# Group numbers loaded at two times, weights centered on VectorE, group biases moved behind the first projection

## The edit

GpSimd loads the group numbers of units 0 and 1 at the start and those of units 2 and 3 between its two expert sums. The weights to be centered come in the early block in the layout in which they are used; VectorE sums their rows, subtracts the mean in place, and spreads the centering matrix into the state tile, which GpSimd did before. TensorE's SMALL shrinks to BIAS (group biases only), into another PSUM tile and behind PROJ.0; its bias addition on VectorE goes behind the second rotation, and the first scores wait for it. The orders of all three engines are changed. Of the dummy matmuls in front of the fold there are nine before and after; the new constant HOLD is used nowhere.

```diff
-WARM = 9
+WARM, HOLD = 9, 0
...
-EARLY = [("ident", CH), ("center", D), ("wvT", 2 * D), ("w_out", HID), ("b_out", 1), ("decay", 4), ("b_sh", NL),
-         ("expert_ids", 1), ("wqk", 2 * D)]
+EARLY = [("ident", CH), ("center", D), ("decay", 4), ("b_sh", NL), ("expert_ids", 1), ("b_col", 1), ("wqk", 2 * D),
+         ("wv", D), ("w_outT", D), ("b_row", D)]
 LATE = [("mask", CH), ("w_in", HID), ("b_in", 1), ("wsh", NL * HID)]
 
 
...
-PE_ORDER = parse("""TOKA.0 TOKB.0 TOKA.1 SMALL.0 TOKB.1 PROJ.0 TOKA.2 PROJ.1 TQK.0 TOKB.2 STATE.0 SC.0 TQK.1 RC.0 PROJ.2 SC.1
-    INN.0 TOKA.3 STATE.1 VAR.0 TOKB.3 RC.1 STATE.2 INN.1 PROJ.3 IN.0 TQK.2 VAR.1 L0.0 SC.2 RC.2 STATE.3 INN.2
-    TQK.3 T0.0 IN.1 VAR.2 L1.0 L0.1 SC.3 T1.0 T0.1 IN.2 RC.3 OUT.0 INN.3 L1.1 VAR.3 VAR2.0 L0.2 T1.1 IN.3
-    T0.2 OUT.1 L0.3 L1.2 T0.3 VAR2.1 T1.2 L1.3 OUT.2 T1.3 VAR2.2 OUT.3 VAR2.3""")
-DVE_ORDER = parse("""QT.0 SMALLD.0 SUM.1 ROPER.0 ROPEA.0 ROPER.1 ROPEA.1 SUM.2 ST.0 MASK.0 ROPER.2 ROPEA.2 MASK.1 ST.1 ST.2
-    MUL.0 ROPER.3 ROPEA.3 MASK.2 MUL.1 ST.3 R0.0 MUL.2 MASK.3 R1.0 R0.1 RES.0 MUL.3 R1.1 R0.2 RES.1 FIN.0
-    R0.3 R1.2 FIN.1 RES.2 R1.3 RES.3 FIN.2 FIN.3""")
-ACT_ORDER = parse("""YA.0 Y.0 KT.0 WVC.0 Y.1 V.0 QKT.0 Y.2 V.1 QKT.1 HC.0 V.2 SQ.0 LN.0 Y.3 EXP.0 HC.1 SQ.1 RIN.0 QKT.2 V.3
-    LN.1 EXP.1 Z0.0 HC.2 SQ.2 QKT.3 RIN.1 LN.2 EXP.2 Z1.0 Z0.1 RIN.2 HC.3 SQ.3 SQ2.0 Z1.1 LN.3 EXP.3 LN2.0
-    Z0.2 EXP2.0 RIN.3 Z0.3 SQ2.1 Z1.2 LN2.1 EXP2.1 Z1.3 SQ2.2 LN2.2 EXP2.2 SQ2.3 LN2.3 EXP2.3""")
+PE_ORDER = parse("""TOKA.0 TOKB.0 TOKA.1 PROJ.0 TOKB.1 BIAS.0 TQK.0 STATE.0 PROJ.1 TOKA.2 RC.0 TOKB.2 TQK.1 SC.0 PROJ.2
+    STATE.1 INN.0 TOKA.3 VAR.0 TQK.2 SC.1 RC.1 TOKB.3 INN.1 STATE.2 IN.0 PROJ.3 VAR.1 SC.2 L0.0 RC.2 STATE.3
+    INN.2 T0.0 TQK.3 IN.1 VAR.2 L1.0 L0.1 SC.3 T1.0 T0.1 IN.2 RC.3 OUT.0 INN.3 L1.1 VAR.3 VAR2.0 L0.2 T1.1
+    IN.3 T0.2 OUT.1 L0.3 L1.2 T0.3 VAR2.1 T1.2 L1.3 OUT.2 T1.3 VAR2.2 OUT.3 VAR2.3""")
+DVE_ORDER = parse("""QT.0 ROPER.0 ROPEA.0 SUM.1 ST.0 ROPER.1 ROPEA.1 BIASD.0 SUM.2 MASK.0 ROPER.2 ROPEA.2 ST.1 MASK.1 MUL.0
+    ST.2 ROPER.3 ROPEA.3 MASK.2 MUL.1 ST.3 R0.0 MUL.2 MASK.3 R1.0 R0.1 RES.0 MUL.3 R1.1 R0.2 RES.1 FIN.0 R0.3
+    R1.2 FIN.1 RES.2 R1.3 RES.3 FIN.2 FIN.3""")
+ACT_ORDER = parse("""YA.0 Y.0 KT.0 Y.1 V.0 QKT.0 V.1 Y.2 QKT.1 HC.0 SQ.0 V.2 LN.0 QKT.2 EXP.0 Y.3 HC.1 SQ.1 RIN.0 LN.1 EXP.1
+    V.3 Z0.0 HC.2 SQ.2 QKT.3 RIN.1 LN.2 EXP.2 Z1.0 Z0.1 RIN.2 HC.3 SQ.3 SQ2.0 Z1.1 LN.3 EXP.3 LN2.0 Z0.2
+    EXP2.0 RIN.3 Z0.3 SQ2.1 Z1.2 LN2.1 EXP2.1 Z1.3 SQ2.2 LN2.2 EXP2.2 SQ2.3 LN2.3 EXP2.3""")
...
-        w_qkv = early_sb[:, early_w - 2 * D:early_w + D]
-        w_vc = early_sb[:, early_w:early_w + D]
+        w_qkv = early_sb[:, early_at["wqk"][0]:early_at["wv"][1]]
+        wo_c = const("w_outT")
+        uncentered = early_sb[:, early_at["wv"][0]:early_at["b_row"][1]].rearrange("p (k d) -> p k d", k=3)
 
         weff = sb("weff", [128, TQ * 2, OG * OS])
         qy = sb("qy", [128, NU, UC, B, CH])
...
-        setup_ps = ring_bank[:, 1, :]
-        wvc_ps, woc_ps, boc_ps = setup_ps[:, 0:D], setup_ps[:, D:2 * D], setup_ps[:, 2 * D:2 * D + 1]
-        bias_ps = setup_ps[:, 3 * D:3 * D + NL * NG].rearrange("p (l g) -> p l g", l=NL)
+        bias_ps = pair_ps[:, 0, 0:NL * NG].rearrange("p (l g) -> p l g", l=NL)
...
             ids = [[pool.alloc_register(f"pool_expert{u}_{i}") for i in range(POOL_G)] for u in range(NU)]
+
+            def load_ids(u):
+                pool.load(ids[u], route_sb[0:1, u * UG + DMA_G:(u + 1) * UG])
+
             pool.wait_ge(route_in, 16)
-            for u in range(NU):
-                pool.load(ids[u], route_sb[0:1, u * UG + DMA_G:(u + 1) * UG])
-
+            load_ids(0)
+            load_ids(1)
             pool.wait_ge(early_in, 16)
             decay = const("decay")
-            for c in range(UC):
-                g.tensor_copy(st[y_half[c], :, c, :, :],
-                              const("center", y_half[c]).unsqueeze(1).unsqueeze(1).broadcast_to([D, NU, B, D])
-                              ).then_inc(center_set, 1)
-                pool.wait_ge(center_set, c + 1)
             pool.wait_ge(rope_in, 16)
             for i in range(2):
                 col = 1 + (2 if i == 0 else 0)
...
-            for i in (0, 2):
+
+            def expert_sum(i):
                 pool.wait_ge(experts_in[i], 16)
                 part = experts[:, 4 * i:4 * i + 4, :, :].rearrange("p e l h -> p e (l h)")
                 g.tensor_tensor(part, part, wres[:, :, :].rearrange("p l h -> p (l h)").unsqueeze(1)
                                 .broadcast_to([HID, 4, NL * HID]), ALU.add).then_inc(sum_pool, 1)
 
+            expert_sum(0)
+            load_ids(2)
+            load_ids(3)
+            expert_sum(2)
             pool.wait_ge(sum_pool, 2)
             pool.wait_ge(sum_dve, 2)
             for u in range(NU):
...
-            def small_products():
-                pe.wait_ge(early_in, 16)
+            def bias_products():
                 pe.wait_ge(b_routed_in, 16)
                 pe.wait_ge(onehot_done, 1)
-                c1 = const("center", slice(0, D))
-                mm(wvc_ps, const("wvT", slice(0, D)), c1, start=True, stop=True)
-                mm(woc_ps, const("w_out", slice(0, D)), c1, start=True, stop=True)
-                for c in range(UC):
-                    mm(boc_ps[half[c], :], c1, const("b_out", slice(0, D)), start=True, stop=True)
                 for l in range(NL):
                     last = mm(bias_ps[:, l, :], b_routed_sb[:, l, :], onehot[:, :], start=True, stop=True)
-                last.then_inc(setup_mm, 1)
+                last.then_inc(bias_mm, 1)
 
             def tokenize(u, b):
                 pe.wait_ge(x_in[u][b], 16)
...
-                    pe.wait_ge(wvc_done, 1)
+                    pe.wait_ge(centered, 2)
                 for b in range(B):
                     for c in range(UC):
                         last = mm(proj_ps[:, c, b * 3 * D:(b + 1) * 3 * D], qy[y_half[c], u, c, b, :], w_qkv[y_half[c], :],
...
-                    if ring_slot(k, u) == 1:
-                        pe.wait_ge(setup_done, 3)
                     return
                 k0, u0 = use
                 if k0 == "TQK":
...
+                if u == 0:
+                    pe.wait_ge(bias_done, 1)
                 pair_free("SC", u)
                 for b in range(B):
                     for c in range(UC):
...
-            def small_copies():
-                dve.wait_ge(setup_mm, 1)
-                dve.wait_ge(wvc_done, 1)
-                ve.tensor_copy(wo_c[:, :], woc_ps).then_inc(setup_done, 1)
-                ve.tensor_copy(bo_c[:, :], boc_ps).then_inc(setup_done, 1)
+            ve.tensor_reduce(row_sum[:, :], uncentered, mybir.AxisListType.X, ALU.add).then_inc(rows_summed, 1)
+            dve.wait_ge(rows_summed, 1)
+            ve.scalar_tensor_tensor(uncentered[:, 0:2, :], row_sum[:, 0:2].unsqueeze(2).broadcast_to([128, 2, D]), -1.0 / D,
+                                    uncentered[:, 0:2, :], ALU.mult, ALU.add).then_inc(centered, 1)
+            ve.scalar_tensor_tensor(bo_c[:, :], row_sum[:, 2:3], -1.0 / D, const("b_col"), ALU.mult,
+                                    ALU.add).then_inc(centered, 1)
+            for c in range(UC):
+                ve.tensor_copy(st[y_half[c], :, c, :, :],
+                               const("center", y_half[c]).unsqueeze(1).unsqueeze(1).broadcast_to([D, NU, B, D])
+                               ).then_inc(center_set, 1)
+
+            def add_group_bias():
+                dve.wait_ge(bias_mm, 1)
                 ve.tensor_tensor(bias[:, :, :], bias_ps, const("b_sh").unsqueeze(2).broadcast_to([HID, NL, NG]),
-                                 ALU.add).then_inc(setup_done, 1)
+                                 ALU.add).then_inc(bias_done, 1)
 
             def query_tables():
                 dve.wait_ge(rope_in, 16)
...
-            def value_weights():
-                act.wait_ge(setup_mm, 1)
-                se.copy(w_vc, wvc_ps).then_inc(wvc_done, 1)
-
             def tokens(u):
                 for b in range(B):
                     act.wait_ge(tok_mm[b], u + 1)
...
-        "wvT": np.concatenate([a(L0_attn_W_V).T] * 2, 1),
-        "w_out": a(L0_ffn_Wo),
-        "b_out": a(L0_ffn_bo)[:, None],
+        "wv": np.concatenate([a(L0_attn_W_V)] * 2, 0),
+        "w_outT": a(L0_ffn_Wo).T,
+        "b_col": np.concatenate([a(L0_ffn_bo)] * 2)[:, None],
+        "b_row": np.broadcast_to(a(L0_ffn_bo), (128, D)),
```

More of the change, by code:

```diff
@@ L142, in build @@
         wtok_sb = sb("wtok_sb", [128, OS * PATCH + OG * C])
-        early_sb = sb("early_sb", [128, early_w + D])
+        early_sb = sb("early_sb", [128, early_w])
         late_sb = sb("late_sb", [128, late_w])
@@ L186, in build @@
         wgroup = sb("wgroup", [HID, NG, NL, HID])
-        wo_c = sb("wo_c", [HID, D])
+        row_sum = sb("row_sum", [128, 3])
         bo_c = sb("bo_c", [128, 1])
@@ L200, in build @@
         weff_mm, weff_act, weff_dve = sem("weff_mm"), sem("weff_act"), sem("weff_dve")
```

(14 more changed lines are left out.)

## The program it belongs to

```python
h = tok(x, W)                                  # patches, rfft, projection to 64 features
Q, K, V = rope(h @ W_Q), rope(h @ W_K), h @ W_V
h = layernorm(h + (einsum("bqd,bkd->bqk", Q, K) * decay_mask) @ V)
a = relu(h @ Wi.T + bi)
for l in range(2):                             # route gives one of 16 experts for each group of tokens
    a = relu(a @ Ws[l].T + bs[l] + a @ Wr[l, route].T + br[l, route] + a)
h = layernorm(h + a @ Wo.T + bo)
```

## Where the time went without the edit

| | us |
|---|---|
| median of three runs | 67.54 (67.44 to 67.73) |
| the profiled execution's own time | 67.78 |
| its span in the trace | 66.0 |
| TensorE matmuls busy | 56.4 (86%) |
| VectorE busy | 34.6 (52%) |
| ScalarE busy | 30.1 (46%) |
| GpSimd busy | 25.4 (38%) |

### Profiler output for the unedited kernel

One profiled execution on the slowest core, in us unless ns is written; L12 is line 12 of the kernel. 1 busy time (PEld: TensorE's weight loads), 2 busy tenths in 40 slices (PEclk: granted clock), 3 DMA queues, 4 the chain that ended last, 5 costly groups with the idle time before them and its releaser, 6 DMA issues.

```text
span 66.0 us, 2087 instructions
## 1 busy us (share of the span) xinstructions
PE 56.4 (86%) x811; PEld 42.4 (64%) x811; DVE 34.6 (52%) x76; ACT 30.1 (46%) x74; POOL 25.4 (38%) x52
## 2 busy tenths in 40 slices
PE   2996799999578998999989999999999999876300
PEld 1345799898466986999955884986756586631100
DVE  3015306020799998793199176339604965965320
ACT  0435133413020666152558939943598446445340
POOL 2000000199999908999999993000000000000000
PEclk9999999999999999999999999999999999999999
DMA  0899999999999500666065663260000002020112
GB/s 0 231 403 401 406 413 379 352 389 400 359 362 404 229 13 26 213 205 198 28 220 196 208 216 108 93 230 4 10 0 0 0 10 80 0 80 0 39 40 80
DMA packets 7945, 11.58 MB, mean 176 GB/s; under 512 B 752, under 2 KB 6400, under 8 KB 7936
## 3 DMA queue, kind: packets, MB, share of 16 engines
q1 hardware_dynamic: 7584, 10.87, 46.7%
q10 hardware_dynamic: 352, 0.58, 2.3%
HBM read 7.78 MB, written 0.52 MB: 126 GB/s over the span
## 4 chain that ended last, share of the span: by engine, by line
PE 48%; DVE 16%; POOLq 14%; issue 6%; POOL 6%; DMA 4%; ACT 3%; DVEq 0%
POOLq L310 14%; PE ring_bank L513 12%; PE ring_bank L523 6%; PE out_bank L384 5%; PE pair_ps L498 4%; DMA route_sb<-route 4%; PE ln_bank L474 3%; PE ln_bank L490 3%; POOL rope_sb L322 3%; PE pair_ps L459 3%; PE ln_bank L481 3%; DVE qk L641 2%; DVE hid L683 2%; DVE t_cos L626 2%; DVE t_sin L632 2%
## 5 line engine op out<-in xcount | busy, mean ns | idle before, releaser
L340 POOL COPY wgroup<-experts 128x256 f32 x40 | 15.1, 428 | 1.9 <-DVE experts L707 1.9
L384 PE MATMUL out_bank<-x_sb,weff 128*64 128x128 f32 x224 | 13.7, 274 | 1.8 <-ACT weff L747 1.0
L384 PEld LDWEIGHTS out_bank<-x_sb,weff 128*64 128x64 f32 x224 | 12.3, 136 | 2.6 <-ACT weff L747 1.2
L513 PE MATMUL ring_bank<-wgroup,hid 128*32 128x128 f32 x256 | 8.2, 275 | 0.2 <-DVE hid L688 0.2
L513 PEld LDWEIGHTS ring_bank<-wgroup,hid 128*32 128x32 f32 x256 | 6.6, 110 | 2.2 <-DVE hid L688 1.0
L683 DVE TENSOR_TENSOR hid<-ring_bank,bias 128x512 f32<-128x512 f32 x8 | 5.5, 689 | 3.2 <-PE ring_bank L523 3.1
L332 POOL TENSOR_TENSOR experts<-experts,wres 128x1024 f32<-128x1024 f32 x2 | 6.2, 3079 | 0.1
L825 ACT COPY z<-ring_bank 128x512 f32<-128x512 f32 x8 | 4.7, 582 | 3.1 <-PE ring_bank L513 3.0
L315 POOL COPY st<-early_sb 64x512 f32<-64x512 f32 x2 | 1.2, 607 | 12.1 <-issue 12.0
L523 PE MATMUL ring_bank<-early_sb,z 128*128 128x128 f32 x32 | 5.0, 283 | 0.0
L351 PE MATMUL ln_bank<-zeros 128*128 128x512 bf16 x9 | 3.8, 598 | 1.2 <-DVE zeros L581 1.2
(11 more groups left out here) (76 smaller groups left out, 85.5 us busy)
## 6 DMA issues: line engine op xcount, KB each, us to landing
x_sb<-x SPq DMA_DIRECT2D x8, 544.0 KB, 9.3
wgroup<-experts SPq DMA_DIRECT2D x24, 128.0 KB, 2.0
experts<-w_routedT SPq DMA_DIRECT2D x4, 512.0 KB, 11.6
out<-res SPq DMA_DIRECT2D x4, 128.0 KB, 1.7
wtok_sb<-w_tok SPq DMA_DIRECT2D x1, 376.0 KB, 3.2
early_sb<-early ACTq DMA_DIRECT2D x1, 292.0 KB, 6.2
late_sb<-late SPq DMA_DIRECT2D x1, 256.5 KB, 8.6
rope_in_sb<-rope ACTq DMA_DIRECT2D x1, 256.0 KB, 7.8
```

The source lines that it names most:

```text
L340: g.tensor_copy(wgroup[:, u * UG + DMA_G + i, :, :].rearrange("p l h -> p (l h)"), experts[:, bass.ds(e, 1), :, :].rearrange("p e l h -> p ...
L384: last = mm(tok_ps(u, b)[y_half[c], :], weff[:, 2 * a + h, 0:D], x_sb[:, u, b, a, c, :, h * GW:(h + NPATCH) * GW], start=(a + h == 0), sto ...
L513: last = mm(ring(k, u)[rows, i * HID:(i + 1) * HID], hid[:, l, u % 2, c, b * CH + j * GT:b * CH + (j + 1) * GT], wgroup[:, u * UG + i * CG ...
```

## Timing with the edit

Change in run time: -3.4%.

| | before | after |
|---|---|---|
| ratio after to before | | 0.966 (0.956 to 0.976) |
| time by that ratio, us | 67.6 | 65.4 |
| the profiled execution's own time, us | 67.78 | 65.68 |
| span, us | 66.0 | 63.7 |

Some executions are several us longer than the rest of the same kernel (two of the four of the changed kernel, 71.3 and 72.0 us beside 65.1 and 65.7; of the kernel before none of four here, five of 13 beside the first four experiments, at 70.5 to 80.9 us, and none of 11 beside the last three), and the ratios leave them out.

What follows compares the result with a forecast made beforehand. TensorE time was taken as the bound: up to 1.4 us idle plus about 0.9 us removed products, 2.3 us at most, less 0.3 for waits: 67.54 - 2.0 = 65.5 us, range 64.6 to 66.7 us.

Steps and rivals of the forecast that it cites:

- GpSimd's table near 12 us, the projection near 12.5, the rotation near 13.4 us.: Front: rope table ready near 12 us, first projection starts near 12.5, first rotation near 13.4, over 4 us earlier.
- 2.3 us at most.: TensorE ahead of the saturated stretch: upper bound on the gain, from idle time and removed small products.
- 1.4 us of idle time: TensorE from 16.60 to 21.00 us, busy 3.01 of 4.40 us: up to 1.4 us of idle to regain.
- 0.9 us of removed products: TensorE ahead of the first projection: small products removed, 1.3 us left of their stretch less 0.4 for group biases.
- 0.3 us for new waits: New chain through VectorE and ScalarE: 0.3 us of the gain set aside for waits.
- The later two loads should hide.: Between GpSimd's expert sums: two loads, 4.5 us, cost nothing, since the copies still end well before their layers.
- The strongest way to the other side: waits for scores or expert copies, 68.0 us.: Saturated stretch: new orders and later loads make TensorE wait by more than the 2 us gained; slower given 0.07.

Runs made afterwards that it cites:

- the first four experiments: Changed kernel with loads all at the start (71.3 us profiled), old orders (67.1 us profiled), or products on TensorE (1.062); kernel before with split loads alone (0.9955).
- the last three: Changed kernel with GpSimd's copies held: nothing else changed (ratio 0.971), all loads at the start (1.015), or small products on TensorE (0.976).

## Looking back

### Why the prediction was right

The forecast was 65.5 us, 2.0 us less than before, and the changed kernel takes 65.4 us by the ratio of 0.966 (0.956 to 0.976). The mechanism is the forecast one. That the number comes so close is partly luck: the gain was put 0.8 us too low, and a loss of 0.95 us that nobody expected stands against it.

**The main cause.** The change keeps TensorE busy in the first half of the kernel: the first projection no longer stands behind the small products and the fourth token stage, and the rope tables are ready when it ends. From the first token stage to the first feed-forward product the kernel took 27.04 us before and 23.91 us after. In that stretch TensorE was idle for 1.89 us before and for 0.10 us after, and its busy time fell by 1.34 us, some 0.8 us of it the removed products, the rest not traced to single stages. Behind it, to the end, TensorE's stages take 29.7 us in both kernels, so what is won in front comes out at the end.

**"GpSimd's table near 12 us, the projection near 12.5, the rotation near 13.4 us."** Right in kind: they came at 12.4, 13.4 and 14.4 us, the latter two 1 us late because the first token stage began 0.95 us later, behind a longer fold (ten matmuls that combine the token weights).

**"2.3 us at most."** The prediction added 1.4 us of idle time and 0.9 us of removed products, and took off 0.3 us for new waits. The bound was too low, and what saved the sum was a term left out. From the first token stage the gain was 3.13 us (27.04 to 23.91); idle time fell by 1.8 us, not 1.4, as later waits of 0.3 and 0.2 us went as well, and busy time by 1.3 us. Of new waits there was 0.1 us. Against that the fold took 2.29 us in place of 1.27. Whether the change has a part in this is open. Two kernels alike up to there (loads at the start, copies free or held) had folds of 2.27 and 1.29 us, so it varies between executions; but in all four traces with the products on TensorE the fold took 1.27 us, and in the five with the weights centered on VectorE 1.29 to 2.29 us.

**"0.9 us of removed products."** As TensorE time this was about right: before, the products ran from 12.45 to 13.24 us, 0.8 us. As a term of the whole time it is not settled. With the products left on TensorE and all else changed (GpSimd's copies held in both) the ratio was 0.976 in place of 0.971, 0.4 us, and the intervals overlap.

**"The later two loads should hide."** Right, but their place matters far more than the prediction said. GpSimd's second expert sum waits for its transfer anyway; it starts at 20.36 us with the loads ahead of it and at 20.24 and 20.52 us without. With all loads at the start and GpSimd's copies held, though, the rope table is begun at 12.94 us in place of 10.38, VectorE's first rotation sum (its addition of the two products with the rope tables) falls into GpSimd's first expert sum and takes 2.06 us, TensorE waits 2.46 us and its granted clock falls to 0.50: 68.8 us, 1.5% slower than before. The split doesn't rule this out: in a trace with split loads in which GpSimd's inputs landed 1.0 us later, the same sum took 2.00 us and TensorE waited 1.01 us.

**The parts need each other.** The split alone, in the kernel before, gave 0.3 us. With the old orders and all else changed the kernel took 67.1 and 67.8 us, hardly less than before. With all loads at the start and all else changed it was slower than before. The centering on VectorE matters least: without it, copies held, the kernel was still 2.4% faster than before. The early table is of use only if the projection comes early too, and the early projection only if the table does.

**"The strongest way to the other side: waits for scores or expert copies, 68.0 us."** In the trace of the changed kernel TensorE never waited for the copies, but they have another way to cost time: in two of the test kernels (all loads at the start; products on TensorE) VectorE's fourth rotation sum, beside GpSimd's row of copies, took 3.3 and 4.4 us in place of 0.9, and these profiled executions took 71.3 and 71.2 us. In the second of them all four executions took 71.2 to 72.0 us, and with the copies held back and nothing else changed 65.8 to 66.5 us: there the cause is shown. In the changed kernel with the copies held no execution of six came above 67.7 us. That the same blocking made its own executions of 71.3 and 72.0 us is likely but not shown: none of those has a trace, and beside the six the kernel before had no long execution either.

### What to carry to other kernels

Look for the stretch where the bounding engine is idle, and ask of every input of that stretch when it could be there: moving one helper alone gave 0.3 us here, moving all of them together 2.3 us. Register loads on GpSimd don't count as busy, yet four of 2.3 to 2.5 us (ten numbers each) in front of a table held up a rotation; put them where that engine waits for a transfer. When VectorE and GpSimd both work out of SBUF, place the long GpSimd instructions where VectorE's two-input sums don't fall, by a wait if need be: the waits cost nothing that could be measured here.
